# Adding the reconstructions to x1 by DMA instead of by identity products

### Which function is being tuned?

```python
x = x + conv3x3(gn(x), ternary(w), b) + sigmoid(gate) * conv3x3(gn(x), ternary(w_child), b_child)
x = x + omp(gn(x), dictionary)

def omp(z, dictionary):                    # patches of 32 x 4 x 4 = 512 values, 256 per image
    D = dictionary / (norm of each column + 1e-10)      # 512 x 256 atoms
    X = patches of z                                    # 512 x 4096
    G = D.T @ D + 1e-5 * eye;  h_bar = (D.T @ X).T;  h = h_bar
    for k in range(5):                     # five greedy steps, progressive Cholesky
        index = argmax(abs(h), atoms already chosen left out)
        x_stack = solution of G[I, I] x = h_bar[I] for the k + 1 chosen atoms I
        h = h_bar - x_stack @ G[I]
    return D @ coeffs, put back as images
```

### Which lines change?

For images 0 to 13 the reconstruction no longer multiplies x1 by the identity. ScalarE copies the reconstruction from PSUM to a new SBUF tensor `y` (two images deep), and GpSimd issues a DMA from `y` to x1 with `accum_op=add`; the store waits for that DMA. Images 14 and 15 keep the identity products, put ahead of the wait for their coefficients, in the PSUM of h, which is free by then. To make room, x1 keeps 11 images and no longer 12. On TensorE and ScalarE the transposes, copies and reconstructions of the round behind move to other places among the updates, scores and diagonals, and `square_sum` moves too.

```diff
@@ -51,7 +51,8 @@
     NORM_EPS = 1e-10
     JUNK = 3
     DVE_SQUARES = (1, 3)
-    KEPT = 12
+    KEPT = 11
+    BY_DMA = IMAGES - 2
 
     ctx = ExitStack()
     with ctx:
@@ -87,6 +88,7 @@
         gn = sb("gn", [P, 2, 12, IMG_R])
         xb = sb("xb", [P, 2, GR, PAD_W])
         x1 = sb("x1", [P, KEPT, PIX])
+        y = sb("y", [P, 2, PIX])
         z = sb("z", [P, IMG_R, PIX])
 
         score = [sb(f"score{s}", [P, TILES, ATOMS]) for s in range(2)]
@@ -138,6 +140,10 @@
         back_ps = [ctx.enter_context(nc.psum_tensor(f"back_ps{b}", [P, 2, 2 * P], F32)) for b in range(2)]
 
 
+        def halves(t):
+            return [t[:, 0:2, :], t[:, 2:4, :]]
+
+        end_ps = [back_ps, back_ps, halves(h[0]), halves(h[1])]
         final_ps = conv_ps[:, 0, :].rearrange("p (k n) -> p k n", k=CHUNKS)
@@ -193,6 +199,7 @@
         coef_t_done = sem("coef_t_done")
         recon_ps = sem("recon_ps")
         y_done = sem("y_done")
+        y_added = [sem(f"y_added{i}") for i in range(2)]
         y_stored = sem("y_stored")
         place_stored = [sem(f"place_stored{n}") for n in range(IMAGES - KEPT)]
@@ -280,7 +287,10 @@
 
             def store(r, m):
                 n = IMG_R * r + m
-                sp.wait_ge(y_done, 2 * n + 4)
+                if n < BY_DMA:
+                    sp.wait_ge(y_added[n % 2], 16 * (n // 2 + 1))
+                else:
+                    sp.wait_ge(y_done, 2 * n + 4)
                 dst = out[n] if isinstance(n, int) else out[bass.ds(n, 1)].rearrange("a c r w -> (a c) r w")
                 src = x1[:, n % KEPT, :]
                 for q in range(PATCH):
@@ -350,10 +360,23 @@
 
             pool.wait_ge(gram_stored, 16)
 
+            def add_back(n):
+
+                pool.wait_ge(y_done, 2 * n + 4)
+                pool.dma_start(x1[:, n % KEPT, :], y[:, n % 2, :], accum_op=ALU.add).then_inc(y_added[n % 2], 16)
+
+            added_after = {(0, 1): 0, (1, 1): 1, (3, 1): 2}
             for r in range(ROUNDS):
                 for k in range(STEPS - 1):
                     for s in range(2):
                         gather(r, s, k)
+                        if r > 1 and (k, s) == (0, 0):
+                            add_back(IMG_R * (r - 1) - 1)
+                        if r > 0 and (k, s) in added_after:
+                            add_back(IMG_R * (r - 1) + added_after[k, s])
+            add_back(IMG_R * (ROUNDS - 1) - 1)
+            for n in range(IMG_R * (ROUNDS - 1), BY_DMA):
+                add_back(n)
 
 
         @block.tensor
@@ -447,23 +470,45 @@
                                                    coef[:, m, t, k * P:(k + 1) * P], ident[:, :])
                 last.then_inc(coef_t_ps, 1)
 
-            def reconstruct(r, m, final=False):
-
-                n = IMG_R * r + m
-                for q, half in enumerate((1, 0)):
-                    if final:
-                        pe.wait_ge(y_done, 2 * n + q + 1)
-                    for c2 in range(2):
-                        c = 2 * half + c2
-                        res = x1[:, n % KEPT, c:PIX:PATCH]
-                        mm(back_ps[half][:, c2, :], ident[:, :], res, c2 == 0, False, True)
-                    if q == 0:
-                        pe.wait_ge(coef_t_done, n + 1)
-                    for c2 in range(2):
-                        for k in range(CHUNKS):
-                            last = mm(back_ps[half][:, c2, :], d_t[:, k, 2 * half + c2, :], coef_t[:, k, :], False,
-                                      k == CHUNKS - 1, True)
-                    last.then_inc(recon_ps, 1)
+            def residual(n, half, to):
+
+                for c2 in range(2):
+                    c = 2 * half + c2
+                    mm(to[:, c2, :], ident[:, :], x1[:, n % KEPT, c:PIX:PATCH], c2 == 0, False, True)
+
+            def add_atoms(n, half, to, first):
+
+                pe.wait_ge(coef_t_done, n + 1)
+                for c2 in range(2):
+                    for k in range(CHUNKS):
+                        last = mm(to[:, c2, :], d_t[:, k, 2 * half + c2, :], coef_t[:, k, :], first and c2 == 0 and k == 0,
+                                  k == CHUNKS - 1, True)
+                last.then_inc(recon_ps, 1)
+
+            def reconstruct(r, m):
+
+                for half in (1, 0):
+                    add_atoms(IMG_R * r + m, half, back_ps[half], True)
+
+            def last_images():
+
+                r = ROUNDS - 1
+                n = IMG_R * r
+                pe.wait_ge(h_read[0], STEPS * ROUNDS)
+                for half in (1, 0):
+                    residual(n + 2, half, end_ps[2][half])
+                for m in range(2):
+                    coef_transposes(r, m, final_ps)
+                    for q, half in enumerate((1, 0)):
+                        pe.wait_ge(y_done, 2 * (n + m) + q + 1)
+                        add_atoms(n + m, half, end_ps[m][half], True)
+                pe.wait_ge(h_read[1], STEPS * ROUNDS)
+                for half in (1, 0):
+                    residual(n + 3, half, end_ps[3][half])
+                for m in range(2, IMG_R):
+                    coef_transposes(r, m, final_ps)
+                    for half in (1, 0):
+                        add_atoms(n + m, half, end_ps[m][half], False)
 
             for m in range(IMG_R):
                 conv(0, m)
@@ -477,19 +522,21 @@
             def body(r, front, behind):
                 f = r + 1
                 b = r - 1
+                if behind:
+                    coef_transposes(b, 0)
                 correlate(r, 1)
                 if front:
                     x_sums(f)
                 if behind:
-                    coef_transposes(b, 0)
                     reconstruct(b, 0)
                 update(r, 0, 0)
+                if behind:
+                    coef_transposes(b, 1)
+                    reconstruct(b, 1)
                 update(r, 1, 0)
                 if front:
                     conv(f, 0)
                 update(r, 0, 1)
-                if behind:
-                    coef_transposes(b, 1)
                 if front:
                     conv(f, 1)
                 update(r, 1, 1)
@@ -498,19 +545,18 @@
                 update(r, 0, 2)
                 if front:
                     conv(f, 3)
+                if behind:
+                    coef_transposes(b, 2)
                 update(r, 1, 2)
                 if behind:
-                    reconstruct(b, 1)
+                    reconstruct(b, 2)
                 if front:
                     y_sums(f)
                 update(r, 0, 3)
                 if behind:
-                    coef_transposes(b, 2)
-                    reconstruct(b, 2)
-                update(r, 1, 3)
-                if behind:
                     coef_transposes(b, 3)
                     reconstruct(b, 3)
+                update(r, 1, 3)
                 if front:
                     correlate(f, 0)
@@ -518,9 +564,7 @@
             for r in range(1, ROUNDS - 1):
                 body(r, True, True)
             body(ROUNDS - 1, False, True)
-            for m in range(IMG_R):
-                coef_transposes(ROUNDS - 1, m, final_ps)
-                reconstruct(ROUNDS - 1, m, True)
+            last_images()
 
 
         @block.scalar
@@ -604,12 +648,17 @@
                 act.wait_ge(coef_t_ps, n + 1)
                 nc.scalar.activation(coef_t[:, :, :], src[:, :, :], ACT.Copy, scale=-1.0).then_inc(coef_t_done, 1)
 
-            def out_back(r, m):
+            def out_back(r, m, src=back_ps):
                 n = IMG_R * r + m
-                dst = image_of(x1, n).rearrange("p (n c) -> p c n", c=PATCH)
+                if n < BY_DMA:
+                    dst = y[:, n % 2, :].rearrange("p (n c) -> p c n", c=PATCH)
+                    if n >= 2:
+                        act.wait_ge(y_added[n % 2], 16 * (n // 2))
+                else:
+                    dst = image_of(x1, n).rearrange("p (n c) -> p c n", c=PATCH)
                 for q, half in enumerate((1, 0)):
                     hold(act, recon_ps, 2 * n + q + 1)
-                    nc.scalar.activation(dst[:, 2 * half:2 * half + 2, :], back_ps[half][:, :, :], ACT.Copy).then_inc(y_done, 1)
+                    nc.scalar.activation(dst[:, 2 * half:2 * half + 2, :], src[half][:, :, :], ACT.Copy).then_inc(y_done, 1)
 
             act.sem_inc(y_done, 2)
             act.wait_ge(pads_zero, 1)
@@ -652,9 +701,9 @@
                 if front and behind:
                     for m in range(IMG_R):
                         x_statistics(f, m)
+                if behind:
+                    copy_coef(b, 0)
                 scores(r, 1, 0)
-                if behind:
-                    copy_coef(b, 0)
                 if front:
                     root(x_var, x_root, 0, f)
                 diags(r, 0, 0)
@@ -663,63 +712,60 @@
                 if front:
                     norm_x(f, 0)
                 scores(r, 0, 1)
+                if behind:
+                    copy_coef(b, 1)
                 if front:
```

(49 more changed lines are left out.)

### What does the profiler show before the change?

The page is one execution under the profiler, slowest core; times in us unless marked ns, Lnnn a source line. Parts: engine busy times, 40 slices in busy tenths (PEclk is TensorE's granted clock), DMA queues, the critical chain, the costliest instruction groups (busy, mean ns, idle before and its releaser), DMA issues. The chain is left out here.

```text
span 573.5 us, 7787 instructions
## 1 busy us (share of the span) xinstructions
PE 452.8 (79%) x1778; PEld 317.3 (55%) x1778; DVE 483.0 (84%) x2477; ACT 310.7 (54%) x682; POOL 134.9 (24%) x148
## 2 busy tenths in 40 slices
PE   0099866897695968998998598989996446899985
PEld 0043753554594725466787444667794335677653
DVE  4482579989899999997999999997999998969960
ACT  3544456786456458855738759656523235354322
POOL 3000025523200353422002352530005443400000
PEclk9999996999787979998998899989998587989989
DMA  6979212999100137983120343230114121121223
GB/s 104 171 103 154 55 37 74 160 150 132 37 2 1 41 98 142 178 128 74 23 52 29 83 101 83 59 91 0 42 33 110 43 68 38 53 58 37 54 58 73
DMA packets 108189, 43.40 MB, mean 76 GB/s; under 512 B 103408, under 2 KB 103920, under 8 KB 108144
## 3 DMA queue, kind: packets, MB, share of 16 engines
q1 hardware_dynamic: 102000, 26.13, 27.5%
q0 software_dynamic: 6144, 16.79, 11.5%
HBM read 34.24 MB, written 8.65 MB: 75 GB/s over the span
## 5 line engine op out<-in xcount | busy, mean ns | idle before, releaser
L362 PE MATMUL h<-rows,diag 128*128 128x256 f32 x640 | 170.8, 429 | 68.3 <-ACT diag L599 66.3
L347 POOL DMA_INDIRECT rows<-gram,idx_u x128 | 130.4, 1018 | 366.2 <-DVEq L916 335.6
L362 PEld LDWEIGHTS h<-rows,diag 128*128 128x128 f32 x640 | 136.5, 217 | 105.0 <-issue 82.5
L599 ACT ACTIVATE diag<-ident,dx 128x128 f32<-128x128 f32 x320 | 96.8, 388 | 50.1 <-DVEq L1008 40.8
L929 DVE SCALAR_TENSOR_TENSOR junk<-mask,rows 128x256 bf16<-128x256 bf16 x320 | 114.1, 420 | 0.0
L590 ACT ACTIVATE score<-h 128x512 f32<-128x512 f32 x80 | 47.2, 595 | 110.4 <-PE h L362 96.7
L869 DVE MAX8 top<-score 128x8 f32<-128x256 f32 x160 | 63.6, 415 | 24.3 <-ACT score L590 23.5
L362 PE MATMUL h<-d_sb,z 128*128 128x256 f32 x256 | 62.9, 408 | 8.1 <-DVEq L860 7.1
L362 PEld LDWEIGHTS h<-d_sb,z 128*128 128x128 f32 x256 | 61.2, 329 | 9.7 <-issue 7.4
L875 DVE FIND_INDEX8 top_i<-top,score 128x8 uint32<-128x256 f32 x160 | 65.1, 419 | 0.0
L929 DVE SCALAR_TENSOR_TENSOR junk<-mask,h 128x256 bf16<-128x256 bf16 x160 | 65.0, 414 | 0.0
(11 more groups left out here) (138 smaller groups left out, 482.4 us busy)
## 6 DMA issues: line engine op xcount, KB each, us to landing
xa<-in_x SPq DMA_DIRECT2D x64, 128.0 KB, 5.0
out<-x SPq DMA_DIRECT2D x64, 128.0 KB, 2.7
xb<-in_x SPq DMA_DIRECT2D x42, 128.0 KB
rows<-gram,idx_u POOLq DMA_INDIRECT x128
xb<-in_x SPq DMA_DIRECT2D x14, 120.0 KB
rows<-in_x SPq DMA_DIRECT2D x6, 128.0 KB, 4.4
d_sb<-in_L_conv_dictionary SPq DMA_DIRECT2D x4, 128.0 KB, 4.0
gram<-coef_t SPq DMA_DIRECT2D x1, 256.0 KB, 2.1
```

Of the source, the lines that this page charges most:

```text
L347: pool.indirect_dma_start(out=rows[s][:, k, t, :], out_offset=None, in_=gram_dram[:, :], in_offset=bass.IndirectOffsetOnAxis(ap=idx_u[s][: ...
L362: return nc.tensor.matmul(dst, lhs, rhs, start=start, stop=stop, skip_group_check=skip)
L599: last = nc.scalar.activation(diag[s][:, t, j, :], ident[:, :], ACT.Copy, scale=dx[s][:, k, t, j:j + 1])
```

### How fast was the old version?

| engine | busy us | share of span |
|---|---|---|
| TensorE (PE) | 452.8 | 79% |
| VectorE (DVE) | 483.0 | 84% |
| ScalarE (ACT) | 310.7 | 54% |
| GpSimd (POOL) | 134.9 | 24% |

### Faster or slower?

New time over old: 0.9719, so faster.

The changed kernel takes 556.32 us (median of 4 runs, 555.59 to 557.99) against 572.93 us before: a ratio of 0.9719, 95% interval 0.9691 to 0.9746, or 16.6 us less. The profiled execution took 556.41 us with a span of 554.6 us. The one before took 575.3 us with a span of 573.5 us, 2.4 us above the median of that kernel, so differences between the two traces (18.9 us of span) overstate the change a little.

The account below looks back on a forecast made before the run. VectorE was taken to bound the kernel from 120 us on. From 573 us, 4 us for the two full rounds, 5 for the last and 5 for the end left about 559 us, 8 times in 10 between 551 and 568.

Parts of the forecast that it names:

- Its bound: Inside the rounds, gain limited to VectorE's waits for scores: 4.5 us in a full round, 3.4 and 3.7 us in the last two stretches.
- the hidden DMAs: Adding DMAs, 0.5 MB each on GpSimd's queue, cost no time: each issued after a gather whose successor is some 10 us away.
- term for the rounds: Gain inside the rounds: 4 us for the two full rounds together and 5 us for the last.
- term for the end: Products of the last two images: residuals move ahead of the last coefficients, 5 to 6 us less, counted as 5.
- most of the removed work buys nothing: Residual products of 14 images, 55 us on TensorE: most runs beside VectorE, so removing it saves no time.
- The cause as the forecast put it: Last round's reconstructions of 7.08 and 7.07 us, ahead of updates and scores, each shrink by about half, less a copy wait.
- The rival: TensorE's clock falls below 0.81 at 420 to 510 us, adds delay gathers: about 577 us; slower given 0.08.

### Why was the prediction right?

The forecast was 559 us, 8 times in 10 between 551 and 568, and faster; the changed kernel took 556.32 us against 572.93 us. Its bound, VectorE's waits, and the hidden DMAs held. Its term for the rounds was too small and its term for the end too large, so part of the closeness of the number is that the two errors cancel; and it named one of two changes that each remove the waits.

**The main cause.** VectorE bounds the rounds, and it no longer waits for scores at the end of each. Before, it waited 4.5 us in the second and the third round and 7.1 us in the last; after, not at all. The gathers, which follow VectorE, gain 3.1 us over the end of the second round and 4.8 us over the end of the third, and the last coefficients come 15.2 us earlier. The waits came from ScalarE's order: the diagonals for the next update stood behind two copies out of PSUM that waited for TensorE's 7 us of reconstruction, residual products included. Taking the residual products out makes the reconstruction finish sooner, in 3.6 us; the new orders put the diagonals ahead of the copies. Either removes most of the waits: of the 4.5, 4.5 and 7.1 us the orders alone leave 1.0, 1.0 and 2.1 us, the residuals out alone 0.3, 0.3 and 1.2 us. All with the new treatment of the last four images, the kernel took 568.55 us with neither, 560.44 us with the orders alone, 553.51 us with the residuals out and the old orders, and 556.32 us with both.

**VectorE bounds, and most of the removed work buys nothing.** Right. TensorE was busy for 40.3 us less and the time fell by 16.6 us.

**What comes back inside the rounds.** The forecast bounded it by VectorE's waits for scores, the right bound, and then took only part of it: 4 us for the two full rounds and 5 for the last. The step that was mis-sized is this one. The traces show 7.9 us (the gathers' 3.1 and 4.8) and 7.2 us (from there to the last coefficients), close to the waits of 9.0 and 7.1 us; 1.6 us of the second round's gain went to the new wait for the sums. The forecast halved each block of reconstruction and did not look at which queue held the late instruction; once the diagonals came in time, the whole wait went, not half. By the medians the rounds gave 568.55 - 556.32 = 12.2 us against 9. The traces' sum is larger, but the trace with the old rounds and only the new end was itself 1.5 us ahead of the kernel before when the last coefficients came, with nearly the same waits, so that 1.5 us of the sum are scatter between executions and not the change.

**The cause as the forecast put it.** It spoke of shorter reconstructions on TensorE only, and gave no share to the new orders. Its mechanism is enough by itself: with it and the old orders the kernel took 553.51 us. As a complete account it was wrong: with the residual products put back in 12 images and the new orders kept, the kernel still took 560.44 us.

**The end.** The forecast took 5 us off the products of the last two images, whose residuals move ahead of the coefficients. It was 3.7 us by the two traces, 2.9 us by putting the old end into the changed kernel (559.26 us), and 3.8 us by the new end alone (568.55 against 572.36 us); the step was mis-sized. Half of each image's 7.1 us of products did stay, 3.73 us for the last one, and the bare waits for the copy were 0.69 and 1.15 us against 0.7 assumed. What the forecast missed is the clock: image 14's products took 5.42 us, at a granted clock of 0.68. In the traces of four kernels with the new end (alone, with the orders alone, with the residuals out and the old orders, with the transposes put back) these 16 products took 3.72 us, at 1.00, and the stretch from image 14's transposes to the end was 17.1 us, 5.4 us shorter than before. The lower clock took 1.7 us of it in the changed kernel's profiled execution.

**The adding DMAs are hidden.** Right. With all 14 left out the kernel took 556.74 us. Each moved 0.5 MB and landed in 4.7 us (median). The forecast's reason was off in size: it took the next gather to be some 10 us away, and that gather began 4.0 us behind GpSimd's issue of the add in one place (205.36 and 209.38 us) and 0.3 us behind it in another (428.09 and 428.40 us). The Trainium skill, DMA: Bandwidth & Descriptors, section "SWDGE vs HWDGE vs iDMA", says that a DMA that accumulates has to be issued by GpSimd. The trace agrees: all 14 stand on GpSimd's queue, and the bytes of the software queue grow from 16.79 to 24.13 MB.

**The rival.** It had TensorE idling more, granted less than its 0.81 at 420 to 510 us, the adds holding up gathers, updates late by some 3 us per round (a size that no row gave) and about 577 us. In that stretch the granted clock was 0.91 after, not lower. It was lower elsewhere: 0.93 against 0.97 at 220 to 320 us, 0.81 from 510 us on against 0.95, and 0.905 against 0.917 over the whole span. That cost 1.7 us at the end in the profiled execution, and no wait for scores after 140 us but one of 0.3 us.

**What the forecast did not name.** The new order puts the first image's coefficient transposes, which wait 7.72 us for VectorE, ahead of the second stream's correlation and the channel sums. VectorE waits 2.1 and 1.6 us for those sums at the start of two rounds. Putting the transposes back removed those waits, but the kernel took 556.11 us, with new waits of 2.6, 1.3 and 1.5 us behind one update in each of three rounds, which ran at a lower clock than in the changed kernel; so what they cost is not settled. Nor is it shown why both changes together (556.32 us) are no faster than the residuals out with the old orders (553.51 us).

### What carries over to other kernels?

Where the bounding engine waits, follow the wait to the instruction that came late and read what stands in front of it in its own queue: here it was a copy that nobody needed soon, waiting for another engine's long block. Moving that copy behind the urgent instruction, or shortening the block, removes the same wait, and it can be removed only once: 8.1 us and 15.0 us alone, 12.2 us together. And work taken off an engine beside the bottleneck is worth the waits it causes on the bottleneck, 4.5, 4.5 and 7.1 us here, and not its own busy time, here 40 us.

### What did the runs show of the hardware that was not expected?

The 24 products of one update in the second round took 5.42 us in the changed kernel and 7.11 us with the first image's transposes put back, after TensorE had idled 1.89 and 2.01 us; the granted clock of the stretch was 1.00 and 0.83. The 16 products of image 14 took 5.41 us in the changed kernel, at a granted clock of 0.68, after short idle times of 1.06 and 0.69 us before its transposes and its products. With the residuals out and the old orders they took 3.72 us at 1.00, after 0.76 and 0.69 us. In the last round the same 24 products took 6.99 us after 5.02 us of idle time in the changed kernel, and 8.42 us after only 3.59 us with the transposes put back. An idle time before a block alone does not tell its clock in these traces. The Trainium skill, TensorE: Matmul & The Clock Gate, section "What's actually happening", says that the clock is either 1.2 or 2.4 GHz by how busy the engine has been lately. By that, a mean of 0.68 or 0.83 is a stretch with part of it at the lower level. The trace agrees: the slow block of image 14 took 1.45 times as long as the fast one (5.41 and 3.72 us), and not twice.

Some of these kernels scatter more than the one before (571.23 to 574.49 us in nine runs): with the residuals out and the old orders 552.45 to 557.30 us, with the transposes put back 553.77 to 559.35 us, four runs each. Of the latter, the run at a mean clock of 0.907 was the fastest and the one at 0.893 the slowest, but one at 0.892 took 555.80 us. A difference of 2 or 3 us between such kernels needs more than four runs each.
